# Another order of one software-pipelined step on all engines of a windowed-attention kernel

## What was changed

The list of each engine is put in another order, and the banks are shared out anew. On TensorE the output projection comes right behind the query product, and V, the first scores and the first weighted values stand one behind the other; two of the three first MLP products follow these, and the transposes of the second layer norm stand between those of the probabilities. VectorE takes the first row maximum ahead of the second layer norm's statistics; GpSimd takes the inverse root of the second layer norm one step later in its list; ScalarE takes the first exponentials and the keys at the head of the next step. The work itself, its shapes and the number of instructions are the same..

```diff
@@ -139,7 +139,7 @@
 
         ps = ctx.enter_context(nc.psum_tensor("ps", [128, 8, 512], F32))
 
-        BV, BX, BT_ = 5, 6, 6
+        BV, BX, BT_ = 4, 5, 4
 
         AO_COL = 128
 
@@ -369,6 +369,8 @@
 
             def half(g, e):
                 if live(g - 4, STRIPS):
+                    inv_root(ve2, rs2, mv2, ln2_var, ln2_eps, ln2_rstd, g - 4)
+                if live(g - 4, STRIPS):
                     normalised(xt2, rs2, ln2_centred, ln2_rstd, ln2_applied, g - 4)
                 if live(g - 2, STRIPS):
                     pool.wait_ge(rowmax[1], g - 1)
@@ -380,8 +382,6 @@
                 if live(g - 1, STRIPS):
                     pool.wait_ge(rowmax[0], g)
                     shift(0)
-                if live(g - 3, STRIPS):
-                    inv_root(ve2, rs2, mv2, ln2_var, ln2_eps, ln2_rstd, g - 3)
 
             halves(pool, half)
 
@@ -553,20 +553,20 @@
                     ln_stats(5, st1, mv1, xt1, ln1_stats, ln1_var, ln1_eps, ln1_centred, g)
                 if live(g - 3, STRIPS):
                     dve.wait_ge(proj, g - 2)
-                    residual(7, g - 3, 1 - e)
+                    residual(6, g - 3, 1 - e)
                 if live(g - 1, STRIPS):
                     dve.wait_ge(scores[0], g)
                     biased_scores(0, g - 1, 1 - e)
                 if live(g - 2, STRIPS):
                     dve.wait_ge(pv[0], g - 1)
                     normed_outputs(0, g - 2)
-                if live(g - 3, STRIPS):
-                    dve.wait_ge(ln2_tok, g - 2)
-                    ln_stats(7, st2, mv2, xt2, ln2_stats, ln2_var, ln2_eps, ln2_centred, g - 3)
                 if live(g - 1, STRIPS):
                     if due(g - 1):
                         dve.wait_ge(shifted[0], g - 1)
                     row_maximum(0, g - 1)
+                if live(g - 3, STRIPS):
+                    dve.wait_ge(ln2_tok, g - 2)
+                    ln_stats(7, st2, mv2, xt2, ln2_stats, ln2_var, ln2_eps, ln2_centred, g - 3)
                 if live(g - 1, STRIPS):
                     dve.wait_ge(scores[1], g)
                     biased_scores(1, g - 1, 1 - e)
@@ -579,7 +579,7 @@
                     row_maximum(1, g - 1)
                 if live(g - 4, STRIPS):
                     dve.wait_ge(fc2_done, g - 3)
-                    mlp_residual(4, g - 4, e)
+                    mlp_residual(6, g - 4, e)
                 if isinstance(g, int) and g == STRIPS + STAGES - 1:
                     channel_stats(0, 0, range(NW))
 
@@ -727,54 +727,54 @@
                 nc.scalar.copy(qch[:, e], ps[:, bank, 0:TOK]).then_inc(q_ready, 1)
 
             def half(g, e):
+                if live(g - 2, STRIPS):
+                    act.wait_ge(shifted[0], g - 1)
+                    exponentials(0)
+                if live(g - 1, STRIPS):
+                    act.wait_ge(k_proj, g)
+                    spread_keys(7, 1 - e)
                 if live(g - 3, STRIPS):
                     act.wait_ge(ao_tr[1], g - 2)
                     outputs(1)
                 if live(g - 2, STRIPS):
                     act.wait_ge(probs_tr[0][0], g - 1)
                     transposed(0, 0)
+                if live(g - 4, STRIPS):
+                    act.wait_ge(xh2_tr, g - 3)
+                    mlp_inputs(7)
                 if live(g - 2, STRIPS):
                     act.wait_ge(probs_tr[0][1], g - 1)
                     transposed(0, 1)
                 if live(g - 1, STRIPS):
                     act.wait_ge(q_proj, g)
                     queries(4, 1 - e)
+                if live(g - 2, STRIPS):
+                    act.wait_ge(shifted[1], g - 1)
+                    exponentials(1)
                 if live(g - 1, STRIPS):
                     act.wait_ge(v_proj, g)
-                    token_values(6, 1 - e)
-                if live(g - 2, STRIPS):
-                    act.wait_ge(shifted[1], g - 1)
-                    exponentials(1)
-                if live(g - 4, STRIPS):
-                    act.wait_ge(xh2_tr, g - 3)
-                    mlp_inputs(4)
+                    token_values(7, 1 - e)
                 if live(g - 4, STRIPS):
                     act.wait_ge(fc1_done[1], g - 3)
-                    gelu(1, 4)
+                    gelu(1, 7)
+                if live(g - 4, STRIPS):
+                    act.wait_ge(fc1_done[2], g - 3)
+                    gelu(2, 6)
                 if live(g - 2, STRIPS):
                     act.wait_ge(probs_tr[1][0], g - 1)
                     transposed(1, 0)
                 if live(g - 2, STRIPS):
                     act.wait_ge(probs_tr[1][1], g - 1)
                     transposed(1, 1)
-                if live(g - 4, STRIPS):
-                    act.wait_ge(fc1_done[0], g - 3)
-                    gelu(0, 5)
                 if live(g - 2, STRIPS):
                     act.wait_ge(ao_tr[0], g - 1)
                     outputs(0)
                 if live(g, STRIPS):
                     act.wait_ge(xh_tr, g + 1)
-                    to_windows(7)
-                if live(g - 4, STRIPS):
-                    act.wait_ge(fc1_done[2], g - 3)
-                    gelu(2, 4)
-                if live(g - 1, STRIPS):
-                    act.wait_ge(shifted[0], g)
-                    exponentials(0)
-                if live(g, STRIPS):
-                    act.wait_ge(k_proj, g + 1)
-                    spread_keys(7, e)
+                    to_windows(5)
+                if live(g - 4, STRIPS):
+                    act.wait_ge(fc1_done[0], g - 3)
+                    gelu(0, 6)
 
             halves(act, half)
 
@@ -900,48 +900,46 @@
                 if live(g - 3, STRIPS):
                     pe.wait_ge(ao_normed[1], g - 2)
                     to_output_channels(1)
+                if live(g - 2, STRIPS):
+                    pe.wait_ge(biased[1], g - 1)
+                    pe.wait_ge(probs[0], g - 1)
+                    transposed_probs(0, 0)
                 if live(g, STRIPS):
                     if live(g - 3, STRIPS):
                         pe.wait_ge(ao_normed[1], g - 2)
-                    elif live(g - 5, STRIPS):
-                        pe.wait_ge(gelu_done[0], g - 4)
                     elif live(g - 1, STRIPS):
-                        pe.wait_ge(ln1_centred, g)
+                        pe.wait_ge(xh_ready, g)
                     pe.wait_ge(xl_loaded[e], ((g) // 2 + 1) * (64 if e else 32))
                     to_tokens(5, xl[:, e], ln1_tok)
-                if live(g - 2, STRIPS):
-                    pe.wait_ge(biased[1], g - 1)
-                    pe.wait_ge(probs[0], g - 1)
-                    transposed_probs(0, 0)
+                if live(g - 4, STRIPS):
+                    if live(g - 1, STRIPS):
+                        pe.wait_ge(k_ready, g)
+                    else:
+                        pe.wait_ge(ln2_centred, g - 3)
+                    pe.wait_ge(ln2_applied, g - 3)
+                    to_channels(7, xt2, xh2_tr)
                 if live(g - 2, STRIPS):
                     pe.wait_ge(biased[1], g - 1)
                     transposed_probs(0, 1)
-                if live(g - 1, STRIPS):
-                    if live(g - 5, STRIPS):
-                        pe.wait_ge(mlp_out, g - 4)
-                    elif live(g - 2, STRIPS):
-                        pe.wait_ge(q_ready, g - 1)
-                    project(wq, 4, q_proj)
                 if live(g - 1, STRIPS):
                     if live(g - 3, STRIPS):
                         pe.wait_ge(ao_ready[1], g - 2)
                     elif live(g - 2, STRIPS):
-                        pe.wait_ge(v_ready, g - 1)
-                    values(6)
+                        pe.wait_ge(q_ready, g - 1)
+                    project(wq, 4, q_proj)
                 if live(g - 3, STRIPS):
-                    if live(g - 1, STRIPS):
+                    if live(g - 5, STRIPS):
+                        pe.wait_ge(mlp_out, g - 4)
+                    elif live(g - 4, STRIPS):
+                        pe.wait_ge(resid, g - 3)
+                    pe.wait_ge(ao_ready[1], g - 2)
+                    out_project(6)
+                if live(g - 1, STRIPS):
+                    if live(g - 4, STRIPS):
+                        pe.wait_ge(xh2_ready, g - 3)
+                    else:
                         pe.wait_ge(k_ready, g)
-                    elif live(g - 4, STRIPS):
-                        pe.wait_ge(ln2_centred, g - 3)
-                    pe.wait_ge(ao_ready[1], g - 2)
-                    out_project(7)
-                if live(g - 4, STRIPS):
-                    if live(g - 1, STRIPS):
-                        pe.wait_ge(q_ready, g)
-                    elif live(g - 5, STRIPS):
-                        pe.wait_ge(mlp_out, g - 4)
-                    pe.wait_ge(ln2_applied, g - 3)
-                    to_channels(4, xt2, xh2_tr)
+                    values(7)
                 if live(g - 1, STRIPS):
                     if live(g - 2, STRIPS):
```

(137 more changed lines are left out.)

## What the kernel has to compute

```python
def L0(x, ...):                            # Swin block on x [16, 96, 56, 56]
    xt = x as tokens [16, 3136, 96]
    xn = ln(xt, norm1_w, norm1_b)            # over the 96 channels
    win = 7x7 windows of xn rolled by (-3, -3)      # 64 windows of 49 tokens an image
    q, k, v = win @ qkv_w.T + qkv_b          # 12 heads of 8 channels
    attn = softmax(q * 8**-0.5 @ k.T + bias + mask)
    o = (attn @ v) @ proj_w.T + proj_b       # windows put back, rolled by (3, 3)
    xres = xt + o
    h = gelu(ln(xres, norm2_w, norm2_b) @ fc1_w.T + fc1_b)     # 384 hidden
    return xres + h @ fc2_w.T + fc2_b

def L1(X, ...):                             # on the block's result
    Xn = (X - mean) * rsqrt(var + 1e-5) * gamma + beta         # over an image
    Q, K, V = w_in @ Xn
    A = sum over pixels of cos_sim(K) * V    # cos_sim: over the channels
    return w_out @ (A * cos_sim(Q)) + b_out + X
```

## The kernel as it stood

| | |
|---|---|
| time, median of 3 runs | 2613.68 us (2606.91 to 2626.51) |
| the profiled execution, time and span | 2624.78 us, span 2622.7 us |
| busy, share of the span: TensorE, its weight loads | 96%, 70% |
| VectorE, ScalarE, GpSimd | 73%, 71%, 57% |
| one step of the first stage, from one transpose of probabilities (1007.74 us) to the same of the next strip (1023.02 us) | 15.28 us |
| longest wait of VectorE, 800 to 1600 us: the residual add (L539) for the output projection | 94.9 us in 52 steps |
| longest wait of GpSimd there: the subtraction of the row maximum (L367) | 333.3 us in 53 steps |

### Profiler output for the unedited kernel

One profiled execution on the slowest core, in us unless ns is written; L12 is line 12 of the kernel. 1 busy time (PEld: TensorE's weight loads), 2 busy tenths in 40 slices (PEclk: granted clock), 3 DMA queues, 4 the chain that ended last, 5 costly groups with the idle time before them and its releaser, 6 DMA issues.

```text
span 2622.7 us, 117776 instructions
## 1 busy us (share of the span) xinstructions
PE 2525.0 (96%) x48516; PEld 1844.1 (70%) x48516; DVE 1906.5 (73%) x4751; ACT 1871.4 (71%) x3196; POOL 1483.2 (57%) x1448
## 2 busy tenths in 40 slices
PE   2999999999999999999999999999998899999997
PEld 1777777777777777777777777777775567777776
DVE  4777777777777777777777777777775567777774
ACT  1788888888888888888888888888885445555551
POOL 3555555555555555555555555555553567777773
PEclk9999999999999999999999999999999689999997
DMA  2122222222222222222222222222222122222221
GB/s 32 22 30 30 32 28 28 31 31 28 30 32 28 28 31 30 28 31 31 28 29 31 30 28 32 30 28 30 31 29 41 37 68 74 73 73 73 71 56 47
DMA packets 556717, 98.34 MB, mean 37 GB/s; under 512 B 542235, under 2 KB 555069, under 8 KB 555118
## 3 DMA queue, kind: packets, MB, share of 16 engines
q1 hardware_dynamic: 556142, 97.42, 22.9%
q0 software_dynamic: 512, 0.04, 0.0%
HBM read 58.72 MB, written 38.54 MB: 37 GB/s over the span
## 4 chain that ended last, share of the span: by engine, by line
issue 39%; POOL 32%; PE 24%; DVE 2%; SPq 1%; ACT 0%; POOLq 0%; DMA 0%; DVEq 0%
POOL s_b L367 14%; PE ps L1087 10%; POOL rs L355 9%; POOL xt L361 6%; PE ps L1055 3%; PE ps L1045 3%; PE ps L1064 2%; POOL ve L353 2%; SPq L273 1%; PE ps L872 1%; PE ps L845 1%; PE ps L850 1%; PE ps L888 1%; PE ps L833 1%; PE ps L864 0%
## 5 line engine op out<-in xcount | busy, mean ns | idle before, releaser
L367 POOL TENSOR_TENSOR s_b<-s_b,mx 113x1176 f32<-113x1176 f32 x256 | 559.9, 2187 | 803.0 <-DVE mx L498 803.0
L491 DVE TENSOR_TENSOR s_b<-ps,bmt 113x1176 f32<-113x1176 f32 x256 | 354.4, 1384 | 136.9 <-PE ps L864 136.8
L692 ACT COPY pts<-ps 113x588 f32<-113x588 f32 x512 | 318.4, 648 | 78.2 <-PE ps L872 66.0
L872 PEld LDWEIGHTS ps<-ident,s_b 113*113 113x113 f32 x3072 | 337.7, 180 | 37.9 <-issue 10.9
L872 PE MATMUL ps<-ident,s_b 113*113 113x113 f32 x3072 | 352.0, 265 | 0.3 <-DVE s_b L491 0.3
L498 DVE TENSOR_REDUCE mx<-s_b 113x24 f32<-113x1176 f32 x256 | 350.1, 1368 | 0.1
L888 PEld LDWEIGHTS ps<-vtok,pts 49*49 49x49 f32 x24576 | 305.4, 122 | 56.9 <-issue 56.7
L688 ACT ACTIVATE s_b<-s_b 113x1176 f32<-113x1176 f32 x256 | 310.1, 1211 | 48.9 <-POOL s_b L367 48.9
L888 PE MATMUL ps<-vtok,pts 49*49 49x9 f32 x24576 | 329.1, 189 | 1.0 <-issue 1.0
L845 PE MATMUL ps<-xh,fc 97*128 97x392 f32 x768 | 323.3, 503 | 1.2 <-ACT xh L714 1.2
L792 ACT ACTIVATE sq<-ps 98x384 f32<-98x384 f32 x256 | 125.5, 490 | 267.9 <-PE ps L1087 256.4
(11 more groups left out here) (104 smaller groups left out, 4577.5 us busy)
## 6 DMA issues: line engine op xcount, KB each, us to landing
xi<-y_scratch SPq DMA_DIRECT2D x16, 1176.0 KB, 7.2
out<-ob SPq DMA_DIRECT2D x128, 147.0 KB, 1.9
xl<-x SPq DMA_DIRECT2D x64, 139.1 KB, 3.4
xr<-x SPq DMA_DIRECT2D x64, 139.1 KB, 2.4
y_scratch<-xo SPq DMA_DIRECT2D x64, 139.1 KB
xl<-x SPq DMA_DIRECT2D x64, 79.5 KB, 2.0
xr<-x SPq DMA_DIRECT2D x64, 79.5 KB, 2.7
y_scratch<-xo SPq DMA_DIRECT2D x64, 79.5 KB, 1.9
```

Of the source, the lines that this page charges most:

```text
L367: nc.gpsimd.tensor_tensor(rows, rows, mx[:, a].unsqueeze(2).to_broadcast([PR, 2 * NH, Q]), ALU.subtract).then_inc(shifted[a], 1)
L491: nc.vector.tensor_tensor(s_b[:, a].rearrange("p u (i j) k -> p (u i) j k", j=NJ)[:, :, :, 0:Q], ps[0:PR, 0:NJ, 0:2 * SP_].rearrange("p j ...
L692: nc.scalar.copy(pts[:, u], ps[0:PR, 2 * u:2 * u + 2, 0:HP * PT_].rearrange("k b (c q) -> k b c q", q=ODD)[:, :, :, 0:Q]).then_inc(probs_t ...
L872: ins = nc.tensor.transpose(ps[0:PR, 2 * u + p // HP, p % HP * PT_:p % HP * PT_ + PR], s_b[:, a, u].rearrange("p h k -> p (h k)")[:, 2 * p ...
```

## On the chip

Change in run time: -0.51%.

| | before | after |
|---|---|---|
| median of 20 runs each | 2621.63 us | 2605.01 us |
| ratio, 95% interval | | 0.9949 [0.9925, 0.9973] |
| the profiled execution, time and span | 2624.78 us, span 2622.7 us | 2591.17 us, span 2589.2 us |
| one step, mean of 6 or 7 (add behind the MLP, L545, start to start) | (1099.15 - 992.29) / 7 = 15.27 us | (1091.12 - 1000.34) / 6 = 15.13 us |
| last such add of the first stage starts at | 2027.69 us | 2015.22 us |

The ratio is taken over the fast runs alone, while the medians take in the executions in a slower state too, so it is not their quotient. It is worth some 13 us (0.51% of 2621.63). The two profiled executions lie 33.5 us apart, but only 12.5 us of it are in the first stage, where the change is.

A forecast was written before the change was run, and what follows sets the result against it. The prediction took TensorE to bound the first stage, with 0.25 us a step of order costs falling to 0.16 to 0.25 us, saving 0 to 12 us over 128 steps. It forecast 2605 us, range 2574 to 2632 us.

The forecast's parts named there:

- TensorE sets the time and has no wait to lose: First stage, 800 to 1600 us: TensorE busy 800.00 of 800 us, so only what the order costs it can be won.
- A meeting costs 0.07 to 0.09 us: On TensorE, where wide products and small-matmul groups meet: 0.09 us on the way in, 0.07 us on the way out.
- V into the scores costs 0 to 0.09 us: On TensorE in the new order, V running straight into the first scores: something between 0 and 0.09 us a step.
- The sum: 0 to 0.09 us a step: First-stage stretch: 0.25 us a step before, 0.16 to 0.25 after; saves 0 to 12 us over 128 steps.
- No new stall: New lists of ScalarE, VectorE and GpSimd keep over half a microsecond ahead of TensorE at each wait; TensorE stays full.
- The strongest way to the other side: Scores or first MLP product wait 0.3 us a step for ScalarE's copies: 38 us, 2652 us; slower by over 1%: 0.16.

## Looking back

### Why the prediction was right in the time, and what it mis-sized

The main cause: TensorE is never idle inside the first stage's loop, and it runs through the same matmuls 0.14 us a step sooner (15.27 to 15.13 us) because wide products meet groups of small matmuls less often: read off TensorE's list, a step has six such meetings before and four after. With only the stretch from the first half's transposed probabilities to its weighted values put in the new order, and the banks that it needs, the step took 15.12 us and the kernel 0.9929 of its time before; it has four meetings too. With V and the output projection alone changed back in the changed kernel, which makes six, the step was 15.30 us and the ratio 1.0023 with an interval on both sides of 1. With one MLP product put between the first scores and the first values of the changed kernel, again six, it was 15.33 us.

- *TensorE sets the time and has no wait to lose.* Right: it is busy for 800.00 of 800 us before and after. As ends are modelled, busy time alone would hide a wait of some hundredths: when, in the kernel before, V alone was moved beside the scores, the output projection took 0.74 us between two wide products, where the query product took 0.67 us, as the transposes behind it waited for the query copy; the timeline shows that wait on the weight load and no idle time of the matmuls. So what is said of the order rests on the starts.
- *A meeting costs 0.07 to 0.09 us.* Right for the products from which it was read, and 0.10 to 0.11 us for others. The query product took 0.67 us between wide neighbours and 0.76 us ahead of V. The output projection took 0.74 us behind V, 0.76 us ahead of it, and 0.83 us with small matmuls on both sides. An MLP product put between scores and values took 0.86 us. Four wide transposes took 0.43 us ahead of the scores and 0.33 to 0.34 us between wide neighbours, 0.09 to 0.10 us less, where the prediction had estimated 0.09 us.
- *V into the scores costs 0 to 0.09 us.* It is the low end: V took 0.87 us to the output projection and 0.86 us to the scores, and the scores 0.67 us before and 0.68 us after.
- *The sum: 0 to 0.09 us a step.* This step failed by its size: the step fell by 0.14 us. The places that it counted gave 0.09 us, its upper end: the query product 0.09 and the transposes ahead of the first scores 0.10 us won, the output projection 0.02 us and the way out of the first values 0.08 us given back (two MLP products in 1.42 us, against 0.67 us for a lone one). But it took the way out of the first values to cost nothing before, where transposes stood behind them: these took 0.37 us, and 0.34 us where they stand now, and the MLP product behind them 0.69 us in place of 0.67 us, another 0.05 us. It did not look at the second scores: moving the first layer norm's transposes away from them won 0.09 us, and the MLP product that took their place paid 0.11 us. The last 0.02 us are spread over the rest.
- *No new stall.* Right inside the loop, wrong at its end: as the last strips drain, TensorE stood still for 3.03 us in the middle of the second weighted values, for nothing that the profile shows, and ran the next product at a granted clock of 0.50. From the strip whose add starts at 243.8 us to the first one of the drain, 115 steps later, the change wins (1999.03 - 243.84) - (1983.94 - 243.80) = 15.1 us; from there to the last add it gives back 31.28 - 28.66 = 2.6 us. So the 12.5 us of the first stage are a larger gain a step, less a loss that the prediction did not have, and they come near its 0 to 12 us because the two go against each other. That the median after is 2605.01 us, just the 2605 us that were predicted, is luck as well: the prediction took 8.7 us off 2613.68 us, the median of three runs before, where twenty runs before give 2621.63 us and the ratio is worth 13 us. How much of the stop belongs to the change is open: the other kernels stopped in the same product for 1.30 to 3.33 us, the kernel before for 0.45 us, each in one profile.
- *The strongest way to the other side: scores or MLP wait 0.3 us a step for ScalarE's copies of query and V.* It did not happen in the change, since V's copy (done at 1005.00 us) is needed only by the MLP product at 1006.29 us. It is a real danger all the same: with V alone moved beside the scores and the banks left as they were, the first values came 0.17 us late behind V's copy, the transposes of the second layer norm waited for the query copy, and the step rose to 15.45 us. The new banks make room for the order; they bring no time by themselves, as the run with only V and the output projection changed back shows.

The Trainium skill, page "TensorEngine Tiling (Array Packing)", section "Tiling Modes", says that changing the tiling mode, and not just the tile, drains TensorE. The trace agrees for wide against small, with 0.07 to 0.11 us each time (0.03 us for the transposes behind the first values); that a drain takes this time, no row shows by itself. V, scores and values use three shapes of small tile (97, 32 and 49 rows), and there the rows show no price that a wide neighbour would not have brought as well: V takes 0.86 us ahead of the scores and 0.87 us ahead of the output projection.

### What to carry to other kernels

Where TensorE is full, list its work in order and count the places where wide products and groups of small matmuls meet; nearly each one cost 0.07 to 0.11 us here, read from start to start and not from the modelled ends. Put the small groups one behind the other and the wide products beside each other, and then ask of each move which copy must now be done sooner, and whether a shared bank makes the next group wait for it. A gain of a hundredth of the step is confirmed by the step's own period, which a profile gives to 0.01 us over an even number of steps (here they alternate: 15.22 and 15.32 us before), sooner than by the kernel's time, and the start and the drain of the pipeline are added up apart.

### What the runs showed that I had not expected

- The cost sits on the wide side. A wide product with one small neighbour took 0.74 to 0.78 us, with two 0.83 to 0.86 us, while V, scores and values kept 0.86 to 0.87, 0.67 to 0.68 and 1.21 to 1.22 us wherever they stood, when they waited for no copy.
- The weight loads show the same thing from the other side. Between wide products the first weight load of the next starts ahead of it: the output projection's at 1002.46 us, 0.32 us before its matmul. V's first load starts at 1003.53 us, 0.01 us before its matmul, although V waits for nothing that came late (behind V, in the kernel before, the output projection's first load started with its matmul, at 1010.58 us):

```profile
1002.46 0.16 PEld L854 LDWEIGHTS ps<-ao,wp 97*96 97x96 f32 x1
...
1003.53 0.81 PEld L839 LDWEIGHTS ps<-wv,xh 97*49 97x49 f32 x32 [0.58 <-issue]
```

- TensorE's waits without a releaser stand at the start and the end of the first stage, where steps are unrolled or the loop has just begun: 0.22 to 1.66 us each at the start and 0.28 to 3.33 us each at the end, over all the kernels. Between 230 and 1950 us the view of its waits lists none. What it waits for there was not tried.
